# Deferring the tail of each attention chunk into the next chunk of a gated delta-rule layer

**Profile.** One profiled execution on the slowest core, in us unless ns is written; L12 is line 12 of the kernel. 1 busy time (PEld: TensorE's weight loads), 2 busy tenths in 40 slices (PEclk: granted clock), 3 DMA queues, 4 the chain that ended last, 5 costly groups with the idle time before them and its releaser, 6 DMA issues.

```text
span 3247.0 us, 15925 instructions; the slowest of 8 cores (3239.9 to 3247.0 us)
## 1 busy us (share of the span) xinstructions
PE 1276.8 (39%) x5156; PEld 567.9 (17%) x5208; DVE 1042.1 (32%) x1904; ACT 388.4 (12%) x527; POOL 70.0 (2%) x136
## 2 busy tenths in 40 slices
PE   1224433333444334433444434333344433333344
PEld 0001112222111112222111112222211111222211
DVE  0012244455001434455201244544301234555400
ACT  0001220000212110000212111000112112000111
POOL 0000000000000000000000000000000000000000
PEclk9998655555676665555676765565576675565566
DMA  7441200000122210000022210000022220000022
GB/s 170 73 62 30 35 13 0 1 0 1 26 45 52 39 19 1 0 1 1 13 45 54 44 26 1 0 1 0 7 45 52 39 39 0 0 1 0 1 39 58
DMA packets 24820, 83.88 MB, mean 26 GB/s; under 512 B 3548, under 2 KB 3967, under 8 KB 24614
## 3 DMA queue, kind: packets, MB, share of 16 engines
q0 software_dynamic: 18800, 65.13, 12.3%
q1 hardware_dynamic: 5942, 17.74, 1.5%
HBM read 139.60 MB, written 8.39 MB: 46 GB/s over the span
## 4 chain that ended last, share of the span: by engine, by line
PE 36%; DVE 30%; DMA 17%; issue 9%; ACT 6%; DVEq 1%; ACTq 0%; POOLq 0%; POOL 0%
DVE y_blk L559 6%; PE ps_p L1062 5%; DMA w_str<-wf_a 5%; DMA z_blk<-wmod 4%; PE ps_p L529 4%; PE ps_q L1062 3%; PE ps_q L529 3%; PE ps_o L1029 3%; DVE Rt L870 2%; DVE Pp L854 2%; DMA w_str<-wq 2%; DMA w_str<-wf_w 2%; PE ps_g L862 2%; PE ps_p L839 2%; PE ps_o L600 2%
## 5 line engine op out<-in xcount | busy, mean ns | idle before, releaser
L529 PE MATMUL ps_p<-h_blk,w_str 128*128 128x512 bf16 x368 | 166.0, 623 | 329.5 <-ACT z_blk L539 100.2
L1081 DVE TENSOR_SCALAR y_blk<-y_blk,gates_fm 128x512 bf16<-128x512 bf16 x32 | 11.3, 353 | 601.5 <-ACT y_blk L1077 601.5
L559 DVE SCALAR_TENSOR_TENSOR y_blk<-z_blk,convw_sb,y_blk 128x512 bf16<-128x512 bf16 x288 | 194.0, 746 | 3.8
L529 PEld LDWEIGHTS ps_p<-h_blk,w_str 128*128 128x128 bf16 x384 | 49.3, 137 | 426.7 <-issue 426.7
L529 PE MATMUL ps_q<-h_blk,w_str 128*128 128x512 bf16 x384 | 122.6, 476 | 0.0
L862 PE MATMUL ps_g<-Rt,Pp 128*128 128x128 bf16 x384 | 56.2, 300 | 138.7 <-DVE Qp L857 123.7
L854 DVE CAST Pp<-ps_p 128x512 bf16<-128x512 f32 x96 | 66.4, 692 | 114.1 <-PE ps_q L846 100.7
L1029 PE MATMUL ps_o<-wo_sb,ss_tm 128*128 128x512 bf16 x240 | 85.6, 535 | 27.7 <-ACT ss_tm L1025 27.7
L1062 PE MATMUL ps_p<-kh_blk,w_str 128*128 128x512 bf16 x128 | 56.3, 620 | 98.0 <-DMA w_str<-wf_a 98.0
L500 PE MATMUL ps_tr<-eye_sb,y_blk 128*128 128x128 bf16 x256 | 32.4, 306 | 155.3 <-ACT y_blk L490 114.8
L1062 PE MATMUL ps_p<-qh_blk,w_str 128*128 128x512 bf16 x124 | 55.4, 618 | 96.6 <-DMA w_str<-wf_a 95.7
(11 more groups left out here) (222 smaller groups left out, 2300.0 us busy)
## 6 DMA issues: line engine op xcount, KB each, us to landing
w_str<-wf_a POOLq DMA_DIRECT2D x32, 512.0 KB, 5.1
z_blk<-wmod POOLq DMA_DIRECT2D x32, 384.0 KB, 4.4
x_tm<-x SPq DMA_DIRECT2D x1, 8192.0 KB, 30.7
w_str<-wq POOLq DMA_DIRECT2D x16, 512.0 KB, 5.1
w_str<-wk POOLq DMA_DIRECT2D x16, 512.0 KB, 5.1
w_str<-wv POOLq DMA_DIRECT2D x16, 512.0 KB, 5.1
w_str<-wf_w POOLq DMA_DIRECT2D x16, 512.0 KB, 5.1
out<-x_tm SPq DMA_DIRECT2D x4, 2048.0 KB, 6.6
```

What stands on the lines that cost most here:

```text
L529: (lambda e, g=g, m=mc, pp=pp: e.matmul(pp[:, 0:512], w_str[:, 256 * g + 128 * (m % 2): 256 * g + 128 * (m % 2) + 128], h_blk[:, 512 * g:5 ...
L559: (lambda e, g=g, j=j: e.scalar_tensor_tensor(y_blk[:, 512 * g:512 * (g + 1)], z_blk[:, 516 * g + j + 1: 516 * g + j + 513], convw_sb[:, c ...
```

**Old kernel.**

| what | value |
|---|---|
| time, median of 3 | 3249.91 us (3246.46 to 3255.34) |
| profiled execution, its own time | 3248.59 us |
| span of the profiled core (slowest of 8) | 3247.0 us (cores 3239.9 to 3247.0) |
| PE busy | 1276.8 us (39%) |
| DVE busy | 1042.1 us (32%) |
| ACT busy | 388.4 us (12%) |
| chain that ended last | PE 36%, DVE 30%, DMA 17%, issue 9%, ACT 6% |
| tail's o_rms transposes L1020, idle before them | 194.4 us over 16 chunks, released by DVE L1010 |
| tail's Wo matmuls L1029 | 85.6 us busy |

**Computes.**

```python
q, k, v = (silu(causal_dwconv(h @ W, conv)) for each of q, k, v)   # 4 heads of 256
o_d = delta_rule_chunkwise(l2norm(q), l2norm(k), v, beta)          # scan with state S
local_short = causal_dwconv(v, fir_short)                          # 3 taps
local_long  = causal_dwconv(v, fir_long)                           # 31 taps
p = softmax((h @ Wl + bl) / temp)                                  # 3 weights per head
local_mix = p[..., 0:1] * v + p[..., 1:2] * local_short + p[..., 2:3] * local_long
o = w_global * o_d + (1 - w_global) * local_mix
o = o * rsqrt(mean(o * o, -1) + EPS) * rms_w
x = x + ga * (o @ Wo)
h = layernorm(x) * (1 + cb) + sb
x = x + gb * tanh(h @ weight @ aux_weight1 @ aux_weight2 + bias)
```

**Change tried.** The tail after orms (transposes, copy, Wo matmuls, addition to x) becomes a function, emit_tail. It is emitted in the next chunk, behind the FIR stage and ahead of the matmuls g1, and for the last chunk of a block right after the loop. The three parts of the mix that do not need ps_o (mA, mB, mC) are emitted in the FIR stage, ahead of that tail, and accumulate in mix_s; only mD is left behind o_mm. The copy of vtm to vtm_prev moves from the end of the chunk to behind exh. The transposed o_rms gets a buffer of its own (ofm_sb, in place of ss_tm), and wfm and attnT become parts of z_blk, whose next writer waits for o_mm.

```diff
--- before.py
+++ after.py
@@ -229,6 +229,8 @@
         kh_blk = _stack.enter_context(nc.sbuf_tensor("kh_blk", [128, 4096], BF16))
         v_blk = _stack.enter_context(nc.sbuf_tensor("v_blk", [128, 4096], BF16))
         z_blk = _stack.enter_context(nc.sbuf_tensor("z_blk", [128, 8 * 516], BF16))
+        wfm = z_blk[:, 0:1024]
+        attnT = z_blk[:, 1024:1536]
         y_blk = _stack.enter_context(nc.sbuf_tensor("y_blk", [128, 4096], BF16))
         zh_q = _stack.enter_context(nc.sbuf_tensor("zh_q", [128, 32], BF16))
         zh_k = _stack.enter_context(nc.sbuf_tensor("zh_k", [128, 32], BF16))
@@ -253,8 +255,7 @@
         vbtm = dtiles[:, 3072:4096]
         vtm_prev = dtiles[:, 4096:5120]
         u2_tm = dtiles[:, 5120:6144]
-        wfm = _stack.enter_context(nc.sbuf_tensor("wfm", [128, 1024], BF16))
-        attnT = _stack.enter_context(nc.sbuf_tensor("attnT", [128, 512], BF16))
+
         Pp = _stack.enter_context(nc.sbuf_tensor("Pp", [128, 1024], BF16))
         Qp = _stack.enter_context(nc.sbuf_tensor("Qp", [128, 1024], BF16))
         Rt = _stack.enter_context(nc.sbuf_tensor("Rt", [128, 1024], BF16))
@@ -262,6 +263,7 @@
         yhat = _stack.enter_context(nc.sbuf_tensor("yhat", [128, 2048], BF16))
         ls_tm = _stack.enter_context(nc.sbuf_tensor("ls_tm", [128, 1024], BF16))
         ss_tm = _stack.enter_context(nc.sbuf_tensor("ss_tm", [128, 1024], BF16))
+        ofm_sb = _stack.enter_context(nc.sbuf_tensor("ofm_sb", [128, 1024], BF16))
         mix_s = _stack.enter_context(nc.sbuf_tensor("mix_s", [128, 1024], F32))
         rsums = _stack.enter_context(nc.sbuf_tensor("rsums", [128, 4], F32))
         rstd2 = _stack.enter_context(nc.sbuf_tensor("rstd2", [128, 4], F32))
@@ -680,6 +682,36 @@
                                           .unsqueeze(3).broadcast_to([128, 4, 4, 3]), ALU.mult)])
             return fin
 
+        state["pend_tail"] = None
+
+        def emit_tail():
+            td = state["pend_tail"]
+            state["pend_tail"] = None
+            ot = st("tensor", PE, [td["orms"], state["pstr_free"]], [
+                (lambda e, j=j: e.transpose(ps_tr[:, 128 * j:128 * (j + 1)],
+                                            o_rms[:, 128 * j:128 * (j + 1)], eye_sb[:]))
+                for j in range(8)
+            ])
+            oev = st("scalar", ACT, [ot, state["ofm_free"]], [
+                lambda e: e.copy(ofm_sb[:], ps_tr[:, 0:1024])])
+            state["pstr_free"] = oev
+            wo_mm = st("tensor", PE, [oev, m_wofold, state["pso_free"]], [
+                (lambda e, g=g, sl=sl: e.matmul(
+                    ps_o[:, 512 * sl:512 * (sl + 1)], ofm_sb[:, 128 * g:128 * (g + 1)],
+                    wo_sb[:, 1024 * g + 512 * sl: 1024 * g + 512 * (sl + 1)],
+                    start=(g == 0), stop=(g == 7)))
+                for sl in range(2) for g in range(8)
+            ])
+            state["ofm_free"] = wo_mm
+            res = st("vector", DVE, [wo_mm], [
+                (lambda e, b=td["b"], n=td["n"]: e.tensor_add(
+                    x_tm[:, 4096 * b + 1024 * n: 4096 * b + 1024 * (n + 1)],
+                    x_tm[:, 4096 * b + 1024 * n: 4096 * b + 1024 * (n + 1)],
+                    ps_o[:, 0:1024]))
+            ])
+            state["pso_free"] = res
+            state["m_x"] = res
+
         for b in range(NB):
             ln_and_h(b, 0)
             m_q = project(b, "wq", qh_blk, zh_q, 0)
@@ -750,6 +782,8 @@
                 state["psu_free"] = exh
                 state["psg_free"] = exh
                 state["pspq_free"][0] = exh
+                state["m_vtmprev"] = st("vector", DVE, [e2, exh], [
+                    lambda e: e.tensor_copy(vtm_prev, vtm)])
                 mscr = mix_s[:].bitcast(BF16)
                 yhat2 = mix_b2[:].bitcast(BF16)
                 _yh = (yhat[:], yhat2)
@@ -796,9 +830,31 @@
                         start=(part == 0), stop=(part == 1)))
                     for ns in range(2) for part in range(2)
                 ])
-                m_fir = st("scalar", ACT, [im2, state["ofm_free"]], [
+                m_fir = st("scalar", ACT, [im2], [
                     lambda e: e.copy(ss_tm[:], ps_u[:, 0:1024])])
                 state["psu_free"] = m_fir
+                mA = st("vector", DVE, [cm, e2, m_bgl, state["m_clamp"]], [
+                    (lambda e, h=h, n=n: e.tensor_scalar(
+                        mix_s[:, 256 * h:256 * (h + 1)], vtm[:, 256 * h:256 * (h + 1)],
+                        sm_e[:, 12 * n + 3 * h: 12 * n + 3 * h + 1], None, ALU.mult))
+                    for h in range(4)
+                ])
+                mB = st("vector", DVE, [mA, m_fir], [
+                    (lambda e, h=h, n=n: e.scalar_tensor_tensor(
+                        mix_s[:, 256 * h:256 * (h + 1)], ss_tm[:, 256 * h:256 * (h + 1)],
+                        sm_e[:, 12 * n + 3 * h + 1: 12 * n + 3 * h + 2],
+                        mix_s[:, 256 * h:256 * (h + 1)], ALU.mult, ALU.add))
+                    for h in range(4)
+                ])
+                mC = st("vector", DVE, [mB, mfl], [
+                    (lambda e, h=h, n=n: e.scalar_tensor_tensor(
+                        mix_s[:, 256 * h:256 * (h + 1)], ls_tm[:, 256 * h:256 * (h + 1)],
+                        sm_e[:, 12 * n + 3 * h + 2: 12 * n + 3 * h + 3],
+                        mix_s[:, 256 * h:256 * (h + 1)], ALU.mult, ALU.add))
+                    for h in range(4)
+                ])
+                if state["pend_tail"] is not None:
+                    emit_tail()
                 g1 = st("tensor", PE, [m_kl2, state["psg_free"]], [
                     (lambda e, h=h, dc=dc, cofs=cofs: e.matmul(
                         ps_g[:, 128 * h:128 * (h + 1)],
@@ -919,7 +975,7 @@
                     for h in range(4) for dc in range(2)
                 ])
                 at_ev = st("vector", DVE, [at_mm], [
-                    lambda e: e.tensor_tensor(attnT[:].rearrange("p (h t) -> p h t", h=4),
+                    lambda e: e.tensor_tensor(attnT.rearrange("p (h t) -> p h t", h=4),
                                               ps_g[:, 0:512].rearrange("p (h t) -> p h t", h=4),
                                               masks_sb[:, 128:256].unsqueeze(1)
                                               .broadcast_to([128, 4, 128]),
@@ -961,52 +1017,29 @@
                     state["psu_free"] = su_ev
                 state["m_S"] = m_supd[-1]
 
-                mix_b = mix_b2[:]
-                mixw = [o_mm, e2, m_fir, m_bgl, state["m_clamp"]]
-                _sqd = [sq_scr[:], mix_s[:, 0:256], mix_s[:, 256:512], mix_s[:, 512:768]]
-                mA = st("vector", DVE, mixw, [
-                    (lambda e, h=h, n=n: e.tensor_scalar(
-                        mix_s[:, 256 * h:256 * (h + 1)], vtm[:, 256 * h:256 * (h + 1)],
-                        sm_e[:, 12 * n + 3 * h: 12 * n + 3 * h + 1], None, ALU.mult))
-                    for h in range(4)
-                ])
-                mB = st("vector", DVE, [mA], [
+                state["z_free"] = o_mm
+                mD = st("vector", DVE, [o_mm, mC], [
                     (lambda e, h=h, n=n: e.scalar_tensor_tensor(
-                        mix_b[:, 256 * h:256 * (h + 1)], ss_tm[:, 256 * h:256 * (h + 1)],
-                        sm_e[:, 12 * n + 3 * h + 1: 12 * n + 3 * h + 2],
-                        mix_s[:, 256 * h:256 * (h + 1)], ALU.mult, ALU.add))
-                    for h in range(4)
-                ])
-                mC = st("vector", DVE, [mB], [
-                    (lambda e, h=h, n=n: e.scalar_tensor_tensor(
-                        mix_s[:, 256 * h:256 * (h + 1)], ls_tm[:, 256 * h:256 * (h + 1)],
-                        sm_e[:, 12 * n + 3 * h + 2: 12 * n + 3 * h + 3],
-                        mix_b[:, 256 * h:256 * (h + 1)], ALU.mult, ALU.add))
-                    for h in range(4)
-                ])
-                mD = st("vector", DVE, [mC], [
-                    (lambda e, h=h, n=n: e.scalar_tensor_tensor(
-                        mix_b[:, 256 * h:256 * (h + 1)], ps_o[:, 256 * h:256 * (h + 1)],
+                        mix_b2[:, 256 * h:256 * (h + 1)], ps_o[:, 256 * h:256 * (h + 1)],
                         wg_t[:, 4 * n + h: 4 * n + h + 1],
                         mix_s[:, 256 * h:256 * (h + 1)], ALU.mult, ALU.add))
                     for h in range(4)
                 ])
+                state["pso_free"] = mD
+                _sqd = [sq_scr[:], mix_s[:, 0:256], mix_s[:, 256:512], mix_s[:, 512:768]]
                 mE = st("vector", DVE, [mD], [
                     (lambda e, h=h: e.scalar_tensor_tensor(
-                        _sqd[h], mix_b[:, 256 * h:256 * (h + 1)], 1.0,
-                        mix_b[:, 256 * h:256 * (h + 1)], ALU.mult, ALU.mult,
+                        _sqd[h], mix_b2[:, 256 * h:256 * (h + 1)], 1.0,
+                        mix_b2[:, 256 * h:256 * (h + 1)], ALU.mult, ALU.mult,
                         accum_out=rsums[:, h:h + 1]))
```

(39 more changed lines are left out.)

**After the run.** New time over old: 0.9741, so faster.

The changed kernel takes 3166.3 us (median, 3163.08 to 3169.32) against 3250.49 us before: a ratio of 0.9741, 95% interval 0.9731 to 0.9752. That is 84 us less, and the forecast was 3166 us. The profiled execution took 3169.32 us, with a span of 3167.8 us on the slowest core. The two profiled executions themselves lie 79.3 us apart. The engines are as busy as before; only the chain is shorter.

The account below looks back on a forecast made before the run. A serial chain of VectorE and TensorE bounds each chunk: 4 x 4.79 + 3 x 0.9 - 3.7, about 18 us per block, 72 us over four, gives 3178 us; 12 us from the clock gives 3166, 8 in 10 between 3130 and 3190.

Parts of the forecast that it names:

- The mix leaves the end of the chunk: At each chunk's end, mA to mC, 4.79 us, leave the chain for VectorE's idle time in the filter stage.
- The tail is moved rather than hidden: At three boundaries per block, the next chunk starts about 10.1 us sooner, 8.45 us return; gain about 0.9 us each.
- In a block's first chunk nothing covers the rest of the mix: In each block's first chunk, no tail covers mB and mC, so the squaring starts later: a loss of 3.7 us.
- TensorE's clock: Wo matmuls directly behind the filter matmuls may get the high clock sooner: 1 us per moved tail, 12 us in all.
- The way to the other side: Before squaring, Wo matmuls, addition and early mix stack up, clock low: 4.8 us more per chunk, 3255 us; slower 0.03.

**Why the prediction was right.**

The main cause: the first three parts of the mix, 4.79 us in each of 16 chunks, were work of VectorE on the serial chain at the chunk's end, and now run in idle time of VectorE that the moved tail opens on TensorE. The stretch from the state update to the normalized output went from 10.61 to 5.82 us per chunk, 76.6 us in all, of a measured gain of 84 us. Neither half does it alone: the early mix without the moved tail gained nothing, the moved tail without the early mix 12 us. Sums below are means over the eight cores, worked out from their traces.

- **The mix leaves the end of the chunk (forecast 4 x 4.79 us per block, 77 us).** Right: 76.7 us.
- **The tail is moved rather than hidden (forecast 0.9 us per boundary, 10.1 us gone and about 9.2 us back).** Right. At the 12 boundaries 9.87 us went from the end of a chunk, 8.1 us came back ahead of the squaring, and the copy of v costs 0.5 us per chunk in its new place: 1.3 us per boundary. With the Wo matmuls done twice in the moved tails, the chunks took 42.7 us more, 3.6 us per tail: there is no slack for them.
- **In a block's first chunk nothing covers the rest of the mix (forecast a loss of 3.7 us).** Right: the stretch ahead of the squaring went from 6.21 to 9.82 us there. With the filter parts of the mix left out it fell back to 6.21 us, while on the slowest core the other twelve chunks kept their 14.6 us.
- **TensorE's clock (forecast 1 us per moved tail, 12 us, in the Wo matmuls).** The step that failed: the place, and that the sum came out close is luck. Counted from the end of ScalarE's copy ahead of them, the 16 Wo matmuls took 5.3 to 6.1 us before, 5.7 on average. In the moved tails they take 5.5 on average, 0.2 us less: 22 of the 96 moved tails, all behind a block's first chunk, need 3.6 us, and the others about 6 us. The gain came behind them, in the stretch from the first step of the squaring to the state update, whose work is unchanged: 10.9 us over 16 chunks, and 15.9 us over the 12 that have a moved tail ahead of them, 1.3 us each. The granted clock of its first steps, from Pp to the first squares (window, PE, PEld, DVE, ACT and POOL busy, then PEclk), is 0.50 in the first fence, before, and 1.00 in the second, after:

```profile
674.40:679.40 5.00, 2.51 (x21) 1.76 (x18) 1.88 (x6) 1.01 (x1) 0.00 (x0) 0.50 0.00 0
```
```profile
665.40:670.10 4.70, 1.47 (x21) 1.00 (x18) 3.01 (x7) 0.00 (x0) 0.00 (x0) 1.00 0.00 0
```

The two values are the levels of 1.2 and 2.4 GHz; ahead of the second window stand the Wo matmuls, ahead of the first a pause of TensorE for a copy by ScalarE and four filter matmuls. The Trainium skill, "TensorE: Matmul & The Clock Gate", section "What's actually happening", says that the clock is gated by how busy the engine has been recently; these two rows agree.

But these first steps hold only 0.14 of the 1.3 us. Most of it, 0.9 us, lies at the stretch's end, in the matmuls of the chunk's output and of the first state update. The same chunk from the copy of wfm to the second state update, before and after:

```profile
702.90:716.10 13.20, 7.74 (x40) 5.17 (x40) 4.33 (x5) 1.07 (x2) 0.00 (x0) 0.63 0.00 0
```
```profile
693.60:705.00 11.40, 6.43 (x48) 4.87 (x48) 4.30 (x5) 1.07 (x2) 0.00 (x0) 0.79 0.00 1
```

The clock changes level inside both windows, and after it is high for a larger part. The 19.4 us of squaring just ahead of them are granted 0.50 in both kernels. Why the end comes out faster, over 20 us behind the moved tail, no run here shows.

- **The way to the other side (the tail and the early mix stack up, 3255 us).** It did not come: alone, the early mix lengthens the stretch ahead of the squaring by 57.9 us and the deferred tail by 94.9 us, together by 111.2 us, so 41.5 us of them overlap. That is also why the halves are worth so little apart. The early mix alone, with the tail left at the chunk's end, changed nothing (ratio 1.0001), and the deferred tail alone, with the mix left behind the state update, gave 12 us (0.996); both together give 84 us, and again a ratio of 0.9737 in a later set. Of the 72 us that only the pair gives, the chunks show 67: the overlap is 41.5 us, and the stretch from the squaring to the state update 15 us, by the clock (10.9 us shorter with the pair; 8.0 longer with the early mix alone, 4.1 shorter with the deferred tail alone). Some 11 us more lie in the other stretches. The last 5 us are not placed: the halves were timed in a set in which the kernel before took 3229 us and not 3250, with a rest of the span outside the chunks that was 17 us shorter.

**What to carry to other kernels.**

On a serial chain, moving a stage of one engine pays little by itself: price the place where it goes, and look for a wait that it opens on the other engine. Take work that does not need the late result out of the end of an iteration and put it under that wait; where the wait is missing (here a block's first chunk) the work stands on the chain again and has to be charged there. Price the halves of such a change together, not one by one.

**What was not expected of the hardware.**

The granted clock of TensorE decides on some microseconds per chunk even where TensorE is idle more than half of the time. The stretch from the squaring to the state update has unchanged work, but on the slowest core it took 38.8 to 41.2 us before, and 38.2 to 38.9 us in the 12 chunks of the changed kernel that have a moved tail ahead of them. On all eight cores none of these 96 stretches took 40.4 us or more. With the deferred tail alone seven of the 12 took 40.6 us or more, so a moved tail is not enough by itself; what else it needs was not tried. With the early mix alone, ten of 16 such stretches took 40.4 us or more, and a saving of 18.5 us on the chain showed as no change in time. Nor do sets of runs agree: the time outside the chunks, where the work is the same, was 1860 to 1862 us for three kernels of one set and 1875 to 1879 us in the others, so a difference of under 20 us is read from the stretches of a trace rather than from times of two sets.
